# Tile 1's self-attention ahead of tile 0's last cross-attention in a two-layer decoder, ternary thresholds on VectorE, and new hand-written orders on five engines

## The chip, the cores and the metric

The kernel runs on the 8 cores of one Trainium2 chip. Each core does one of the 8 sequences of the batch by itself; nothing is exchanged. The metric is the device time of the slowest core in microseconds (us), and the time of a kernel is the median over its runs.

## What is computed

The input of a core is x (256 x 128), a context (512 x 128) and a mask. Six blocks are added to x one after the other, each on a layer norm of x:

```python
x = x + L0_attn(ln(x))          # 16 heads of 8, causal linear attention, phi = elu + 1, out = num / (den + 1e-6)
x = x + L0_xattn(ln(x), ctx)    # 16 heads of 8, softmax over 512 masked keys
x = x + L0_ffn(ln(x))           # 8 experts of 128 x 128, the best 2 by a softmax gate
x = x + L1_attn(ln(x))          # 16 heads of 8, causal softmax within a window of 128 keys back
x = x + L1_xattn(ln(x), ctx)    # 8 heads of 16, attn = softmax(s) - sigmoid(lambda) * softmax(s - 1); layer norm; relu FFN of 512; layer norm
x = x + L1_ffn(ln(x))           # up (512), gelu, down (128), both with ternary weights and rms-normed input
```

softmax(s) and softmax(s - 1) are equal, so the factor of L1_xattn is 1 - sigmoid(lambda) = 1 / (1 + exp(lambda)). A ternary weight is sign(w) where |w| > alpha, with alpha half the mean of |w|, else 0; the kernel computes it as w + (t - w).

## The kernel before

The 256 rows are two tiles of 128, t = 0 and t = 1. The attention blocks are numbered p = 0 to 3 (0 the linear one, 1 and 3 the cross-attentions, 2 the windowed self-attention). "2.1" below is block 2 of tile 1. Tile 1's blocks 0 and 2 need keys and values of tile 0, but nothing of tile 0's block 3.

A block p = 1, 2, 3 of a tile goes like this:

- take (`take(p, t)`): VectorE takes mean and variance (L998 to L1000), GpSimd the inverse root (L321), VectorE writes the normed rows (L1010), TensorE turns them (L469), ScalarE keeps the turned rows (L851), TensorE projects (L630), ScalarE and VectorE split the query into three bf16 parts (L915, L1108 to L1112), and TensorE stacks the parts into a head layout (L640), kept by ScalarE (L923).
- maxima: TensorE multiplies scores (L516), VectorE takes each row's maximum (L1055 for p = 1, L1057 otherwise). A unit is 128 x 512 scores. GpSimd splits the negated maxima (L450 to L452), TensorE turns them (L536), VectorE adds them to the queries (L1067), which is the "shift".
- exponentials: TensorE multiplies again with the shifted queries (L569 to L577), ScalarE exponentiates (L900). There are 64 units in all; `RUNS` gives the order of the blocks, and with it the numbers of the units.
- value sums (AV): TensorE (L601).
- tail (`tail(p, t)`): ScalarE keeps the sums (L905), TensorE turns them (L611), VectorE divides (L1077 to L1088), TensorE turns (L615), ScalarE keeps (L908), TensorE projects (L619), VectorE adds to x (L1098, for p = 3 L1095).

`layers(t)` is what follows block 3: layer norm ln1, FFN (L701, L716), layer norm ln2 (L1165), norm "last", the ternary `up` (L701), gelu (L985), `down` (L731), and the sum of squares of the gelu'd values by TensorE (L736), whose root scales the product of `down` at the end: VectorE L1288, GpSimd L430, VectorE L1291, L1292, L1294, then the output DMA by SP (L291).

GpSimd makes the ternary weights in ten operations of 128 x 512 (L391 to L399), `up` and then `down`, from the threshold `alpha` (VectorE, L1037, out of the sums that TensorE makes at L828).

The keys of blocks 1 and 3 go to DRAM and back: SP stores three parts (L278; the third part needs GpSimd's L410) and loads them into the head layout (L287). The first maxima product of block 1 waits for these loads.

Every engine runs its instructions in one fixed order. The steps of tile 0 (A), tile 1 (B), the context (K), preparations (P), maxima (X), turns or shifts (N), exponentials (E), value sums (V) and idle products (I) are generators; the strings in `ORDER` (L91) say by letters whose next step an engine issues:

```python
def take_turns(order, threads):
    for letter in order:
        next(threads[letter], None)
```

An idle product is a 128 x 512 bf16 product of zeros (L549), whose result nobody reads. Before the change there are 69: 2 lie ahead of 2.1's tail on TensorE and 67 from there on, 16 of them behind the last real product. `RUNS` (L42) before is (1,0), (1,1), (2,0), (3,0), (2,1), (3,1): tile 0's block 3 comes ahead of tile 1's block 2.

Of the kernel before, what the change touches and what calls it, by code (L numbers as in the profile page):

```python
# [7 lines left out]
F32 = mybir.dt.float32  # L8
BF16 = mybir.dt.bfloat16
U8 = mybir.dt.uint8  # L10
ALU = mybir.AluOpType
# [30 lines left out]
RUNS = ((1, 0), (1, 1), (2, 0), (3, 0), (2, 1), (3, 1))  # L42
# [19 lines left out]
def width_of(n):  # L62
# [12 lines left out]
PREPARED = {of: i + 1 for i, of in enumerate(("idle", "V0", "tri", "ones", "V1", "identb", "V3", "select16", "first", "V2", "K2", "window", "ternary"))}  # L75
DVE_PREPARED = {of: i + 1 for i, of in enumerate(("pair", "own_pair", "own", "K1", "K3", "select8"))}


K_LOADS = {1: 16 * 2 * PARTS, 3: 16 * PARTS}
# [13 lines left out]
        "AAAKKAAKKAABAAAAABABABBBABAABAABXXXAXBXXBNXXEEBBBXEXEXNXVXEXBXEXENXEEXENXEXEVXEXENXEXEVVANXAEEAXEAEXXEEVAXAEXN"  # L93
        "AAEXAEAAEXEVAENAEVEAAEEAXXAXVXXNBXKEBNEXBEVNEXVBENEBEEBVVABAABBBAAAIIAAAXXBXXBXXNBBXEEXBBXEXENXEEVXEXNEXEENXXE"
        "NEVVENEAEEVVVABBIBIIIIABBIIIIBBBBXXAXXXXANXIXEEAENEEIEIIEIEVVIIBIIIIIBIIBIIIAIIIIXIINIIBIIBIIBAIIIIIIIIIIAABII"
        "BIBBIIIIBIAIIIIIIEIIIVII",
    "vector":
        "PPPPPPABPABPPPPPAAAPAPPKPAPKABAABPBABBAPAPPPBABXXBXXXXNBXXXXXNXXXXXNXXXXNXXNXXAXNXAXKAXXAAXNAXAAXANAAAXXAXXNBX"
        "NXBXXNBNBBABAABBABXXXXBNBXXBXXXNXBXXNXXNXNKXNABBBABAKXXXXXXNXXANAABABBBBBABAXNABBB",
    "scalar":  # L100
        "AAPAPAAAKKAKKAKAKBKAKAKBKABKAPBEEBEEEEEEEEEBEEEEEAEAEEEAEEAEAEEEEAEKAAEEAAEAEABBEEEEBEEEEBPAABAAAABBBBBEBEEEEB"
        "EEEEEEEAEEEEPBBABBBABAEEEEEEEEEBBBABABBAB",
    "gpsimd":
        "PPPPPABPPPPPPPPKPPAPKKPBPAPPPPBPNNAPNPPNPNPPNPKANPBPANPANNNBKNPABNBPPPNNPANNNPBANNNAPBAPPAPBPBBBAB",
# [11 lines left out]
def columns_of(*widths):  # L116
    at, found = 0, {}
    for name, width in widths:
# [11 lines left out]
C_COLS, C_TOTAL = columns_of(*[(n, 1) for n in ("q0", "k0", "q1", "k1", "q2", "k2", "zero")], ("ffn1", FC))  # L130
R_COLS, R_TOTAL = columns_of(("v0", D), ("v1", D), ("o0", D), ("o1", D), ("v2", D), ("o2", D), ("ln1_g", D), ("ln1_b", D),
                             ("ln2_g", D), ("ln2_b", D), ("ffn2", D), ("gate", NE), ("lambda", 1))


def decoder(nc, x, ctxT, maskq, maskk, weights, columns, rows_in, experts_bias, out):
    with ExitStack() as ctx:
# [158 lines left out]
        def _(pool):  # L295
# [33 lines left out]
            def prepare():  # L329
                link(G.memset(ident[:], 0.0))  # L330
# [3 lines left out]
                yield  # L334
                G.memset(idle[:], 0.0).then_inc(sem("prepared"), 1)
# [52 lines left out]

                for i, name in enumerate(("up", "down")):
                    pool.wait_ge(sem("alpha_ready"), 1)  # L390
                    link(G.tensor_scalar(over[:], w(name), alpha[:, i:i + 1], None, ALU.is_gt))  # L391
                    yield
                    link(G.tensor_scalar(under[:], w(name), -1.0, alpha[:, i:i + 1], ALU.mult, ALU.is_gt))
                    yield
                    link(G.tensor_tensor(over[:], over[:], under[:], ALU.subtract))
                    yield
                    link(G.tensor_tensor(over[:], over[:], w(name), ALU.subtract))
                    yield
                    link(G.tensor_tensor(w(name), w(name), over[:], ALU.add))  # L399
                    yield  # L400
                G.memset(warm[:, 0:1], 0.0).then_inc(sem("prepared"), 1)
# [60 lines left out]
        def _(pe):  # L462
# [11 lines left out]
            def context():  # L474

                pe.wait_ge(sem("ident_ready"), 1)
# [62 lines left out]
            def idle_products():  # L539

                pe.wait_ge(sem("prepared"), PREPARED["idle"])
                for _ in range(ORDER["tensor"].count("I")):
                    n = exp_units[0]
                    if c1_free[0]:
                        pe.wait_ge(sem("KV_ready"), 1)
                        mm(bank(C[1]), idle[:, 0:P], idle[:], start=True, stop=True)
                    else:
                        pe.wait_ge(*((sem("probs_ready"), n - 1) if n >= 2 else (sem("first_probs1"), 4)))
                        mm(bank(EB[n % 2]), idle[:, 0:P], idle[:], start=True, stop=True)  # L549
# [800 lines left out]
```

## Time and profile before

| what | us |
|---|---|
| median of 3 runs | 164.93 |
| the 3 runs | 164.95, 163.5, 164.93 |
| span of the profiled execution, slowest core | 163.1 |
| its other cores | 161.3 to 163.1 |
| busy: TensorE, VectorE, ScalarE, GpSimd | 137.9, 110.0, 73.5, 64.4 |

The profile's span runs from the first to the last instruction of a core. The profiled execution's own device time is not given with it; the median of the runs is 1.83 us above its span. PE is TensorE, PEld its weight loads, DVE is VectorE, ACT is ScalarE, POOL is GpSimd, SP is SyncE.

### The profile page before, as it was taken

The numbers are of one execution on the slowest core, as the hardware profiler recorded it, in microseconds if no ns is written. First come the engines' busy times: TensorE is split into PE (matmuls) and PEld (weight loads), VectorE is DVE, ScalarE is ACT, GpSimd is POOL, SyncE is SP. The second block draws the span as 40 slices with busy tenths as digits, with TensorE's granted clock in tenths as the row PEclk, the third lists the DMA queues.
The fourth block names the chain that finished last, engine by engine and source line by source line (L and its number), as shares of the span: only waits on it lengthen the run. The fifth ranks groups of instructions, "written<-read, shape, count | busy, mean of one in ns | idle before, by whom it ended". The sixth has DMA issues, their size and how long they took to land.

```text
span 163.1 us, 4105 instructions; the slowest of 8 cores (161.3 to 163.1 us)
## 1 busy us (share of the span) xinstructions
PE 137.7 (84%) x1494; PEld 92.3 (57%) x1494; DVE 110.2 (68%) x344; ACT 73.5 (45%) x159; POOL 64.5 (40%) x175
## 2 busy tenths in 40 slices
PE   0199986479999999999988875999976788979999
PEld 0065544246666764878764652876743455647773
DVE  6879887379887488663767659878415694762742
ACT  3076245318467455376545142786631337302420
POOL 7643557301635718130252114953502019921311
PEclk9999999969999999999999999999999999999999
DMA  5989515400000010000001900000000000000000
GB/s 121 123 217 369 211 49 137 118 2 4 0 2 4 0 38 0 4 0 4 0 0 20 177 2 0 4 0 8 0 4 0 0 0 4 0 0 0 4 16 18
DMA packets 3940, 6.77 MB, mean 42 GB/s; under 512 B 1032, under 2 KB 2960, under 8 KB 3728
## 3 DMA queue, kind: packets, MB, share of 16 engines
q1 hardware_dynamic: 3488, 6.04, 13.6%
q10 hardware_dynamic: 432, 0.46, 2.1%
q8 instruction: 12, 0.20, 0.5%
q14 instruction: 8, 0.07, 0.1%
HBM read 5.59 MB, written 0.92 MB: 40 GB/s over the span
## 4 chain that ended last, share of the span: by engine, by line
PE 60%; DVE 17%; DMA 8%; ACT 6%; issue 5%; POOL 2%; SPq 1%; DVEq 0%; POOLq 0%; ACTq 0%
PE ps L601 8%; PE ps L577 7%; PE ps L640 6%; PE ps L549 6%; PE ps L516 6%; DMA k_store<-ctx_parts 5%; PE ps L569 4%; DVE mx L1057 4%; DMA K<-k_store 4%; PE ps L691 2%; PE ps L683 2%; PE ps L701 2%; PE ps L469 2%; PE ps L571 2%; DVE junk L1055 2%
## 5 line engine op out<-in xcount | busy, mean ns | idle before, releaser
L900 ACT ACTIVATE probs<-ps 128x512 f32<-128x512 f32 (+1 forms) x64 | 35.0, 570 | 14.5 <-PE ps L577 13.2
L516 PE MATMUL ps<-K,Q 128*128 128x512 bf16 (+2 forms) x80 | 23.5, 338 | 5.3 <-DMA K<-k_store 2.2
L1055 DVE CUSTOM_DVE_ANT_0 junk<-ps,maskq_add 128x512 bf16<-128x512 f32 x32 | 21.6, 689 | 5.5 <-PE ps L516 5.2
L577 PE MATMUL ps<-Q,K 128*128 128x128 bf16 x240 | 23.2, 219 | 0.6 <-ACT probs L900 0.4
L577 PEld LDWEIGHTS ps<-Q,K 128*128 128x128 bf16 x240 | 18.2, 98 | 8.3 <-ACT probs L900 1.0
L1057 DVE TENSOR_REDUCE mx<-ps 128x1 f32<-128x512 f32 (+2 forms) x32 | 18.5, 615 | 6.1 <-PE ps L516 6.1
L321 POOL TENSOR_TENSOR roots<-mv,power 128x1 f32<-128x1 f32 x14 | 7.9, 561 | 35.1 <-DVE mv L1000 35.0
L450 POOL TENSOR_TENSOR mx<-mx 128x4 f32<-128x4 f32 x20 | 4.0, 198 | 42.4 <-DVE mx L1057 27.3
L549 PE MATMUL ps<-idle 128*128 128x512 bf16 x69 | 18.0, 380 | 0.1
L601 PE MATMUL ps<-probs,V 128*32 128x128 f32 x480 | 16.0, 275 | 0.3 <-ACT probs L900 0.3
L851 ACT COPY hT<-ps 128x128 f32<-128x128 f32 x14 | 3.6, 266 | 25.6 <-PE ps L469 25.6
L516 PEld LDWEIGHTS ps<-K,Q 128*128 128x128 bf16 x80 | 7.8, 100 | 11.6 <-DVE mx L1057 4.0
L601 PEld LDWEIGHTS ps<-probs,V 128*32 128x32 f32 x480 | 12.2, 109 | 2.6 <-ACT probs L900 1.4
L640 PE MATMUL ps<-parts,sel_q 128*128 128x128 bf16 x144 | 11.1, 227 | 2.5 <-DVE parts L1112 1.2
L569 PE MATMUL ps<-maskk_add,identb 128*128 128x512 bf16 x32 | 12.2, 380 | 0.2
L640 PEld LDWEIGHTS ps<-parts,sel_q 128*128 128x128 bf16 x144 | 9.2, 102 | 4.4 <-issue 3.1
L469 PE MATMUL ps<-ident,hn 128*128 128x128 f32 x10 | 3.5, 353 | 8.9 <-DVE hn L1010 8.8
L923 ACT CAST Q<-ps 128x512 bf16<-128x512 f32 x12 | 7.0, 585 | 6.4 <-PE ps L640 6.0
L549 PEld LDWEIGHTS ps<-idle 128*128 128x128 bf16 x69 | 6.8, 102 | 5.1 <-ACT probs L900 0.4
L1067 DVE TENSOR_TENSOR Q<-Q,ps 128x256 bf16<-128x256 bf16 (+1 forms) x20 | 6.2, 311 | 4.9 <-PE ps L536 4.7
L905 ACT COPY OT<-ps 128x256 f32<-128x256 f32 x8 | 3.0, 372 | 10.3 <-PE ps L601 4.7
L469 PEld LDWEIGHTS ps<-ident,hn 128*128 128x128 f32 x10 | 1.6, 156 | 10.5 <-issue 7.2
(207 smaller groups left out, 280.9 us busy)
## 6 DMA issues: line engine op xcount, KB each, us to landing
W<-weights_dram SPq DMA_DIRECT2D x2, 512.0 KB, 12.6
W<-weights_dram SPq DMA_DIRECT2D x1, 896.0 KB, 11.1
k_store<-ctx_parts SPq DMA_DIRECT2D x6, 128.0 KB
rows<-rows_dram SPq DMA_DIRECT2D x1, 516.5 KB, 13.7
K<-k_store SPq DMA_DIRECT2D x2, 192.0 KB
K<-k_store SPq DMA_DIRECT2D x3, 128.0 KB, 6.8
K<-k_store SPq DMA_DIRECT2D x1, 384.0 KB, 5.2
cT<-ctxT_dram ACTq DMA_DIRECT2D x1, 256.0 KB, 3.6
```

Of the source, the lines that this page charges most:

```text
L321: G.tensor_tensor(roots[:, t, 0:1], mv[:, t, 2:3], power[:, 0:1], ALU.pow).then_inc(sem(f"root_ready{t}"), 1)
L469: T_.transpose(bank(C[t])[:, 0:P], src[:, t, :], ident[:]).then_inc(sem(f"turned{t}"), 1)
L516: ins = mm(dst[:, i * keys:(i + 1) * keys], Q[p][:, a, tile_of(t)], K[p][:, b, 0:keys], start=p != 2, stop=True, skip_group_check=True)
L549: mm(bank(EB[n % 2]), idle[:, 0:P], idle[:], start=True, stop=True)
L569: mm(dst, identb[:], maskk_add[:, :, tile_of(t)], start=True, stop=False, skip_group_check=True)
L577: ins = mm(dst[:, at:at + P], K[p][:, b, tile_of(kt)], Q[p][:, a, tile_of(t)], start=p == 3 and kt == 0, stop=True, skip_group_check=True)
L601: ins = mm(dst[32 * j:32 * j + 32], V[p][:, kt, 4 * g + j, :], probs[:, unit % PROBS, at:at + P], start=g == 0 and kt == 0, stop=g + 2 >= ...
L640: ins = mm(bank(dst)[:, i * P:(i + 1) * P], sel_[:, part, lo + i, :], parts[t][:, part, what, :], start=part == 0 and i == 0, stop=part == ...
L900: A.activation(probs[:, n % PROBS, 0:width_of(n)], bank(EB[n % 2])[:, 0:width_of(n)], ACT.Exp, scale=SCALE[FOURS[q][0]]).then_inc(sem("pro ...
L923: A.copy(Q[p][:, 4 * i:4 * i + 4, tile_of(t)], bank(C[t] if p == 2 or i else OUT[t]).rearrange("p (a q) -> p a q", a=4)).then_inc(sem(f"q_ ...
L1055: ins = V_.tensor_tensor_reduce(junk[:, n % 2, :], b, maskq_add[:, t, :], 1.0, NEG_EXP, ALU.add, ALU.max, to)
L1057: ins = V_.tensor_reduce(to, b.rearrange("p (h k) -> p h k", h=len(heads)), AX.X, ALU.max)
```

## The change

1. `RUNS` puts (2, 1) ahead of (3, 0). All five engines' orders are new. In the stretch that this concerns TensorE issued, before: 3.0's take, 3.0's maxima with 2.1's take between them, 3.0's exponentials with 2.1's maxima between them, 2.1's exponentials and value sums, then the tails of 3.0 and 2.1, 3.1's take. Now: 3.0's and 2.1's takes in turns, 2.1's maxima, 2.1's exponentials with 3.0's maxima between them, 2.1's value sums with the first exponentials of 3.0, 2.1's tail with the last four exponentials of 3.0 and its value sums, then 3.1's take with 3.0's tail in it.
2. The ternary weights move to VectorE, in halves of 256 columns and four operations a half (one fused), 16 operations of 128 x 256. They lie between other steps from tile 1's maxima of block 1 to the tail of 3.1; the very last lies right behind the division of 3.1's tail. `up` waits for all four halves.
3. Shorter tails: block 0's 1e-6 is added by ScalarE's copy (a bias column), block 3's factor 1 / (1 + exp(lambda)) goes into the values V3 early on, and the division of blocks 0 to 2 is one operation instead of two.
4. `down` and the sum of squares are issued in halves, in the order down 0, squares 0, squares 1, down 1. On VectorE, tile 1's squares come ahead of tile 0's last sum, which comes ahead of tile 1's.
5. 40 idle products: 5 ahead of the first maxima product, 6 from there to the end of tile 1's experts, 6 to the turn of 3.1's take, 23 from there on, one behind the last squares and none behind the last real product. Those ahead of the first real context product write another bank.
6. Tile 0's `up` and gelu come ahead of tile 1's ln1 turn. GpSimd does `ones` and one more clearing of values ahead of the first two roots.

```diff
-RUNS = ((1, 0), (1, 1), (2, 0), (3, 0), (2, 1), (3, 1))
+RUNS = ((1, 0), (1, 1), (2, 0), (2, 1), (3, 0), (3, 1))
...
-                for i, name in enumerate(("up", "down")):
-                    pool.wait_ge(sem("alpha_ready"), 1)
-                    link(G.tensor_scalar(over[:], w(name), alpha[:, i:i + 1], None, ALU.is_gt))
-                    yield
-                    link(G.tensor_scalar(under[:], w(name), -1.0, alpha[:, i:i + 1], ALU.mult, ALU.is_gt))
-                    yield
-                    link(G.tensor_tensor(over[:], over[:], under[:], ALU.subtract))
-                    yield
-                    link(G.tensor_tensor(over[:], over[:], w(name), ALU.subtract))
-                    yield
-                    link(G.tensor_tensor(w(name), w(name), over[:], ALU.add))
-                    yield
...
+                dve.wait_ge(sem("alpha_ready"), 1)
+                for i, name in enumerate(("up", "down")):
+                    for piece in range(TERNARY_PIECES):
+                        at = slice(piece * (FF // TERNARY_PIECES), (piece + 1) * (FF // TERNARY_PIECES))
+                        link(V_.tensor_scalar(under[:, at], w(name)[:, at], -1.0, alpha[:, i:i + 1], ALU.mult, ALU.is_gt))
+                        yield
+                        link(V_.scalar_tensor_tensor(over[:, at], w(name)[:, at], alpha[:, i:i + 1], under[:, at], ALU.is_gt, ALU.subtract))
+                        yield
+                        link(V_.tensor_tensor(over[:, at], over[:, at], w(name)[:, at], ALU.subtract))
+                        yield
+                        V_.tensor_tensor(w(name)[:, at], w(name)[:, at], over[:, at], ALU.add).then_inc(sem("ternary_ready"), 1)
+                        yield
...
-                pe.wait_ge(sem("prepared"), PREPARED["ternary"])
+                pe.wait_ge(sem("ternary_ready"), 2 * TERNARY_PIECES)
                 wide("up", t)
...
+                def down(half):
+                    pe.wait_ge(sem(f"gelu_done{t}"), half + 1)
+                    for n in (2 * half, 2 * half + 1):
+                        ins = mm(bank(C[t])[:, 0:D], hidden[:, t, n, :], w("down", n * D, D), start=n == 0, stop=n == FC - 1, skip_group_check=True)
...
+                down(0)
+                yield
+                sum_squares(0)
+                yield
+                sum_squares(1)
+                yield
+                down(1)
...
-                A.copy(OT[:, t, :], bank(OUT[t])[:, 0:S]).then_inc(sem(f"ot_kept{t}"), 1)
+                src = bank(OUT[t])[:, 0:S]
+                (A.copy(OT[:, t, :], src) if p else A.activation(OT[:, t, :], src, ACT.Identity, bias=c("den_eps"))).then_inc(sem(f"ot_kept{t}"), 1)
...
                 if p == 3:
-                    ins = V_.tensor_copy(dst[:, :, :, 0:hd], vb)
+                    dve.wait_ge(sem("keep_ready"), 1)
+                    ins = V_.tensor_scalar(dst[:, :, :, 0:hd], vb, keep[:], None, ALU.mult)
...
                 if p == 3:
-                    dve.wait_ge(sem("keep_ready"), 1)
                     link(V_.reciprocal(r[:, :, 0], o[:, :, 16]))
-                    link(V_.tensor_scalar(r[:, :, 0], r[:, :, 0], keep[:], None, ALU.mult))
...
-                    den = o[:, :, 8:18:9]
-                    if p == 0:
-                        link(V_.tensor_scalar(r, den, DEN_EPS, None, ALU.add))
-                        link(V_.reciprocal(r, r))
-                    else:
-                        link(V_.reciprocal(r, den))
-                    for s, at in enumerate(V_AT):
...
+                    link(V_.reciprocal(r, o[:, :, 8:18:9]))
+                    ins = V_.tensor_tensor(An[:, t, :].rearrange("p (s n e) -> p s n e", s=2, e=8), o[:, :, 0:18].rearrange("p n (s e) -> p s n e", s=2)[:, :, :, 0:8],
+                                           r.rearrange("p n s -> p s n").unsqueeze(3).to_broadcast([P, 2, 8, 8]), ALU.mult)
```

## Rows read from the trace of the kernel before

**Rows 1.** Page, parts 1, 2 and 5: busy time, TensorE's clock in 40 slices, exponentials

```profile
PE 137.9 (85%) x1494; PEld 92.6 (57%) x1494; DVE 110.0 (67%) x344; ACT 73.5 (45%) x159; POOL 64.4 (40%) x175
...
PEclk9999999659999999999999999999999999999999
...
L900 ACT ACTIVATE probs<-ps 128x512 f32<-128x512 f32 (+1 forms) x64 | 35.0, 570 | 14.3 <-PE ps L577 13.0
```

**Rows 2.** Cores: span and mean granted TensorE clock

```profile
core 1: 163.1 us, clock 0.979
...
die 1 (median of its cores): 161.7 us, clock 1.000
```

**Rows 3.** Stages of core 1: stretch, length, then busy us of each engine, PEclk

```profile
31.60:41.00 9.40, 8.05 (x54) 4.65 (x55) 7.83 (x26) 4.30 (x9) 2.09 (x8) 0.71 0.01 3
...
93.10:104.30 11.20, 8.04 (x81) 5.59 (x81) 9.19 (x25) 4.23 (x10) 4.81 (x8) 1.00 0.04 7
104.30:119.30 15.00, 14.85 (x249) 11.22 (x245) 9.26 (x21) 10.75 (x20) 7.09 (x19) 1.00 0.01 3
119.30:128.20 8.90, 6.09 (x45) 3.60 (x46) 4.09 (x17) 2.02 (x6) 1.16 (x2) 1.00 0.00 0
```

**Rows 4.** Core 1, timeline: first maxima product, and a norm of block 1's tail

```profile
31.61 1.01 PE L516 MATMUL ps<-K,Q 128*128 128x512 bf16 x2 [0.19 <-ACT Q L923]
...
60.57 0.34 DVE L1010 TENSOR_SCALAR hn<-X,mv,roots 128x128 f32<-128x128 f32 x1
```

**Rows 5.** Core 5, timeline: the same two instructions

```profile
31.20 0.59 PE L516 MATMUL ps<-K,Q 128*128 128x512 bf16 x2 [0.45 <-issue]
...
58.76 0.34 DVE L1010 TENSOR_SCALAR hn<-X,mv,roots 128x128 f32<-128x128 f32 x1
```

**Rows 6.** Core 3, waits in 29 to 36 us: the first maxima product

```profile
PE ps L516 <- DMA K<-k_store: 2.2, 1, 2.2
```

**Rows 7.** Core 1, chain that ended last: 2.1's third part; 2.1's tail to 3.1's maxima

```profile
100.99 0.80 DVE parts L1112
...
119.34 0.38 ACT OT L905
...
124.00 0.36 DVE qn L1010
...
128.67 2.50 DVE mx L1057 x4
```

**Rows 8.** Core 1, the same chain: twelve stack products at either clock; one group's value sums

```profile
33.91 1.28 PE ps L640 x12
...
44.35 0.67 PE ps L640 x12
...
108.23 1.01 PE ps L601 x32
```

**Rows 9.** Core 1, timeline of the end: division of 3.1, last squares, last output

```profile
141.68 1.30 DVE L1078 TENSOR_SCALAR rden<-rden,keep 128x8 f32<-128x8 f32 x1
141.69 1.26 POOL L399 TENSOR_TENSOR W<-W,over 128x512 f32<-128x512 f32 x1
...
157.98 0.95 PE L736 MATMUL ps<-ones,squares 128*128 128x1 f32 x8
158.97 0.16 DVE L1288 TENSOR_SCALAR rms<-ps 128x1 f32<-128x1 f32 x1 [1.28 <-PE ps L736]
...
160.17 0.35 DVE L1294 SCALAR_TENSOR_TENSOR X<-ps,rms,X 128x128 f32<-128x128 f32 x1
```

**Rows 10.** Groups by form, core 1: first and last of five GpSimd ternary operations; VectorE at 128 x 256

```profile
L391 POOL TENSOR_SCALAR over<-W,alpha 128x512 f32<-128x512 f32 x2 | 3.1, 1568 | 0.0
...
L399 POOL TENSOR_TENSOR W<-W,over 128x512 f32<-128x512 f32 x2 | 2.5, 1267 | 0.0
...
L1230 DVE TENSOR_SCALAR qf_own<-qf,own 128x256 f32<-128x256 f32 x2 | 0.6, 348 | 0.0
...
L1285 DVE TENSOR_TENSOR squares<-hidden 128x256 f32<-128x256 f32 x4 | 1.5, 421 | 0.4 <-ACT hidden L985 0.4
```

More of the change, by code:

```diff
@@ L74 @@
 CTX_N = {1: 1, 3: 2}
-PREPARED = {of: i + 1 for i, of in enumerate(("idle", "V0", "tri", "ones", "V1", "identb", "V3", "select16", "first", "V2", "K2", "window", "ternary"))}
+PREPARED = {of: i + 1 for i, of in enumerate(("idle", "V0", "tri", "ones", "V1", "identb", "V3", "select16", "first", "V2", "K2", "window"))}
 DVE_PREPARED = {of: i + 1 for i, of in enumerate(("pair", "own_pair", "own", "K1", "K3", "select8"))}
+TERNARY_PIECES = 2
 K_LOADS = {1: 16 * 2 * PARTS, 3: 16 * PARTS}
@@ L329, in prepare @@
             def prepare():
+                G.memset(idle[:].bitcast(F32), 0.0).then_inc(sem("prepared"), 1)
                 link(G.memset(ident[:], 0.0))
@@ L543, in idle_products @@
                     n = exp_units[0]
-                    if c1_free[0]:
+                    if in_front[0]:
+                        mm(bank(EB[0]), idle[:, 0:P], idle[:], start=True, stop=True)
+                    elif c1_free[0]:
                         pe.wait_ge(sem("KV_ready"), 1)
@@ L548, in idle_products @@
                         pe.wait_ge(*((sem("probs_ready"), n - 1) if n >= 2 else (sem("first_probs1"), 4)))
-                        mm(bank(EB[n % 2]), idle[:, 0:P], idle[:], start=True, stop=True)
+                        mm(bank(EB[n % 2]), idle[:, 0:P], idle[:], start=not mask_laid[0], stop=not mask_laid[0], skip_group_check=True)
                     yield
-            exp_units, c1_free = [0], [False]
+            exp_units, c1_free, in_front = [0], [False], [True]
+            mask_laid = [False]
             def exponentials():
@@ L721, in layers, with sum_squares @@
                 turned_kept("last", t)
[L722 removed]
+                pe.wait_ge(sem("ternary_ready"), 2 * TERNARY_PIECES)
                 wide("up", t)
                 yield
[L726 to L737 removed]
+                def down(half):
+                    pe.wait_ge(sem(f"gelu_done{t}"), half + 1)
+                    for n in (2 * half, 2 * half + 1):
+                        ins = mm(bank(C[t])[:, 0:D], hidden[:, t, n, :], w("down", n * D, D), start=n == 0, stop=n == FC - 1, skip_group_check=True)
+                    if half:
+                        ins.then_inc(sem(f"down_out{t}"), 1)
+                def sum_squares(half):
+                    pe.wait_ge(sem(f"gelu_done{t}"), 2)
+                    pe.wait_ge(sem(f"squared{t}"), half + 1)
+                    for n in (2 * half, 2 * half + 1):
+                        ins = mm(bank(OUT[t])[:, 0:1], squares[:, t, n, :], ones[:, 0:1], start=n == 0, stop=n == FC - 1, skip_group_check=True)
+                    if half:
+                        ins.then_inc(sem(f"squares_out{t}"), 1)
+                pe.wait_ge(sem(f"rows_ready{t}"), NORM_N["ln2"])
+                down(0)
+                yield
+                sum_squares(0)
[3 more added lines that the diff above has]
+                down(1)
                 yield
@@ L1030, in context @@
             def context():
-                for p in (1, 3):
-                    dve.wait_ge(sem("v_proj"), CTX_N[p])
-                    values(p, bank(EB[1]))
-                    yield
-                dve.wait_ge(sem("magnitude_sums"), 1)
-                V_.tensor_scalar(alpha[:], bank(C[0])[:, S:S + 2], 0.5 / (D * FF), None, ALU.mult).then_inc(sem("alpha_ready"), 1)
+                dve.wait_ge(sem("v_proj"), CTX_N[1])
+                values(1, bank(EB[1]))
                 yield
```

63 lines of the change are left out of this document (28 added, 35 removed).

## Prediction

> **What bounds the kernel now.** I read the page first, then the cores, the stages of the slowest core, the chain that ended last, and last the timelines where the chain waits. TensorE is busy 85% of the span and VectorE 67% [rows 1], but that is a mean over stages with different limits. From 104.3 to 119.3 us TensorE is busy 14.85 of 15.0 us: there it is the bound. Around it are two stages where nobody is full: 93.1 to 104.3 (TensorE 8.04 of 11.2 us) and 119.3 to 128.2 (6.09 of 8.9, part of it idle products) [rows 3]. The second is a pure chain: 2.1's sums are kept at 119.34, its normed rows for 3.1 end at 124.36 (124.00 + 0.36), and the first maxima of 3.1 start at 128.67 [rows 7]. From there to the end the chain stays one of waits, tile 1 alone with tile 0's FFN beside it.
>
> A third limit shows only when cores are compared. Core 1 ran at 163.1 us with a mean clock of 0.979, the median of the undisturbed die at 161.7 with 1.000 [rows 2]. In 31.6 to 41.0 core 1 was granted 0.71 [rows 3], so part of it at 1.2 instead of 2.4 GHz. From the first maxima product to the same norm core 1 takes 60.57 - 31.61 = 28.96 us [rows 4], core 5 takes 58.76 - 31.20 = 27.56 us [rows 5]: the slow clock costs 1.4 us there. Before the fall TensorE had stood waiting. On core 3 the reason is seen: 2.2 us for the keys' DMA [rows 6].
>
> **The change, term by term.** All terms are against the profiled execution, span 163.1 us; the median of the runs, 164.93, lies 1.83 above, and I add that back at the end.
>
> *Order of 2.1 and 3.0: -2.2.* The total of products, maxima and exponentials is the same, so I take the last value sums ahead of 3.1 to end near 119.3 as now. What changes is what lies beside 2.1's tail. Today its 5.0 us from 119.34 to 124.36 [rows 7] have only idle products beside them. Then, six exponentials of 3.0 (0.57 us each [rows 1]) and the last group's value sums (1.01 [rows 8]) follow 2.1's last sums: 3.4 + 1.0 = 4.4 us of cover. Against that the tail queues behind exponentials on ScalarE and behind two ternary operations on VectorE, about 1 us by the same durations; and if TensorE and not ScalarE sets the pace, the cover is 3.4. So 1.6 to 2.6 us stay open; I take 2.3 and a gain of 2.7. Of this 0.5 is given back: VectorE's order has tile 0's ln1, whose root comes from GpSimd, ahead of 3.1's first maximum, and by the 4.3 us that this stretch takes today (124.36 to 128.67) it will be late by about half a microsecond. The bounds are 0 (see the second rival) and the whole 5.0.
>
> *Before it: 0, within 1.* 2.1's maxima can't start until 3.0's and 2.1's stack products are both done, some 36 to 60 products; twelve take 0.67 [rows 8]. That costs up to 3 us of start. The 3.2 us that TensorE stands in 93.1 to 104.3 today [rows 3] take most of it up, since both takes now fill each other's gaps.
>
> *3.1's division: -1.3.* L1078 takes 1.30 us at 141.68, beside GpSimd's L399 of 1.26 that starts with it [rows 9]; on eight columns this is a stall, not work. Both are gone: the factor sits in V3, the ternary work is not on GpSimd. After it the reciprocal and the product are next to each other, and ScalarE's copy is late as before. The Trainium skill ("SBUF — State Buffer", Who interferes with whom) has VectorE and GpSimd share one pair of ports, which the first to come holds for its whole instruction; by this rule, the trace agrees (1.30 against a neighbour of 1.26).
>
> *Other stalls behind GpSimd: -0.35.* The third part of 2.1's query takes 0.80 on the chain [rows 7] where an operation of 128 x 256 takes 0.42 [rows 10].
>
> *Halves at the end: -0.45.* The eight squares products end 1 us after 157.98, and the sum L1288 follows [rows 9]. With the first half issued while the second is still being squared, the last squares product comes some 0.7 us earlier. Tile 0's last sum (three operations, 0.35 for the large one as in L1294 [rows 9]) now stands between and gives back 0.25. Bounds: 0 and -0.8. From the last output at 160.52 to the span's end is 2.6 us of DMA; that stays. The 16 idle products behind the last real product hide beside it, so dropping them is worth nothing.
>
> *Ternary on VectorE: +0.5.* Per half: one tensor_scalar (0.35) and three of 0.42 [rows 10], 1.61 us; four halves are 6.4 us. They take off ten GpSimd operations of 1.27 to 2.0, 14.7 us in all, of which [rows 10] shows the first and the last of five groups. VectorE stands 5.7 us in 104.3 to 119.3 and 4.8 in 119.3 to 128.2 [rows 3], and most of the 16 lie where it waits for a root or a turn. The bounds are 0 and 6.4; I take 0.5, near the lower end, since TensorE is the full engine. The cover goes where a ternary operation stands ahead of a maximum or a shift whose product is ready: then the next two maxima products queue behind it, and the exponentials behind those.
>
> The Trainium skill ("GPSIMD Engine Reference", Key points) calls VectorE about twice as fast elementwise. By that, 14.7 us would become an estimated 7.3; by the rows it is 6.4. The sum uses the rows.
>
> *Front: 0, and the clock: -0.7.* GpSimd's reordering and block 0's shorter division bring the queries of block 1 some 0.5 us forward. On core 3 the keys' DMA is last anyway [rows 6], so on the slowest cores it buys nothing. What is worth something is the clock: eight idle products now lie around the first maxima. If they hold it at 2.4 GHz, the 1.4 us of [rows 4, 5] go; but none stands directly ahead of the first maxima product, where the DMA wait is. I take half, 0.7; the ends are 0 and 1.4.
>
> Sum: 163.1 - 2.2 - 1.3 - 0.35 - 0.45 + 0.5 - 0.7 = 158.6 us of span, and with 1.83 a time of 160.4 us. Its own range is 158.5 to 162.3.
>
> **Rivals.**
>
> *The clock falls in the end (slower).* From 2.1's tail on there are 25 idle products instead of 67. The chain behind 119.3 holds some 15 us of real products, mostly single fp32 ones with waits between. At the slow clock twelve stack products take 1.28 instead of 0.67 [rows 8]; with 0.6 more per microsecond of these, the whole stretch at 1.2 GHz costs 9 us, to 169.4. It decides from about half the stretch on, where 4.5 us eat the gain: 165. For it: the fall at 30 us followed on a stretch with TensorE waiting. Against: six idle products stand in the longest wait, and TensorE does other real work (tile 0's up, down and squares) between. The Trainium skill ("TensorE: Matmul & The Clock Gate", What's actually happening) says that the throttled state is the default and activity releases it; by that rule thinning the idle products is the wrong way. Chance 0.09.
>
> *The new order pays nothing.* 2.1's first maxima wait for both takes and the start loses what the tail gains; then 160.4 + 2.2 = 162.6. For it: all of 3.0's maxima used to fill 93.1 to 104.3 (VectorE 9.19 of 11.2 us [rows 3]). Against: the 8.9 us stage has by far the most room. Chance 0.14.
>
> *VectorE becomes the bound.* It stood 67% busy and gets 6.4 us. If half of that lands ahead of maxima, 160.4 - 0.5 + 3.2 = 163.1. For it: its 9.19 of 11.2 us. Against: 104.3 to 119.3 has it at 62%. Chance 0.09.
>
> *The keys' DMA holds everything ahead of it and the clock is kept on all cores.* Then the other 0.7 comes, the ternary work is hidden whole, and the order gains 3.5: 160.4 - 0.7 - 0.5 - 1.3 = 157.9, or a little less. Chance 0.08.
>
> **How the numbers follow.** The forecast has 0.60, the rivals 0.09, 0.14, 0.09 and 0.08. The range 157.4 to 163.3 holds the forecast, the good case, the order that pays nothing and about half of the VectorE case. A measurement of this kernel can tell about 1% from no change, that is 163.3 to 166.6. Faster: 0.60 + 0.14 + 0.08 + some of VectorE = 0.85. Same: 0.09, from VectorE and from a clock that is slow half the way. Slower: 0.06, the rest of the clock case.
>
> **What would show it.** Right: no L1078 and no VectorE operation over 1 us behind 100 us; 2.1's tail beside exponentials of 3.0; the first maxima of 3.1 near 126 instead of 128.7; from the last value sums of 3.1 to the last output 1.7 us less than today; at most 0.4 us from ternary operations on the chain. Wrong: a granted clock under 1 behind 120 us; VectorE over 95% in a stage with TensorE under 90%; the last value sums ahead of 3.1 after 121; or the first maxima of block 1 later than now on every core.

## The result and the profile after

The changed kernel takes 156.72 us (median of 4 runs, 156.61 to 157.20) where the kernel before takes 164.77 (163.50 to 164.95): a ratio of 0.9527, 95% interval 0.9486 to 0.9568. It is 8.0 us faster. The forecast of 160.4 us had the sign and missed the size: the gain is 1.8 times the one forecast, and the time lies under the range. Medians and ranges leave out runs in which one die's cores ran longer at a lower clock, or which took over 1.5% more than the fastest of the same kernel.

The page of the profile after, with the parts that answer to [rows 1], and its cores, which answer to [rows 2]:

```profile
span 154.8 us, 4049 instructions; the slowest of 8 cores (153.7 to 154.8 us)
...
PE 132.6 (86%) x1465; PEld 88.7 (57%) x1465; DVE 114.2 (74%) x350; ACT 73.6 (48%) x159; POOL 50.8 (33%) x164
...
PEclk9999999999999999999999999999999999999999
```
```profile
core 6: 154.8 us, clock 0.998
```

Three things are to be seen. GpSimd went from 64.4 to 50.8 us and VectorE from 110.0 to 114.2. The dip of the clock at 30 us is gone on every core (1.00 on all eight from 28 to 36 us). And TensorE is busy 5.3 us less, with 40 idle products in its order instead of 69, while the span fell by 8.3: 3.0 us of waiting have gone as well.

To see where, I cut both traces at instructions that both have: the starts of VectorE's additions behind each block (y p.t), its first maximum, the combination of the experts (moe t, of tile t), and the last addition and multiplication of each tile. The stretches are the same on all cores to 0.05 us while the clock is 1.00, so the differences can be read one by one. The slowest core of each profile:

| stretch | before, core 1 | after, core 6 | difference | forecast |
|---|---|---|---|---|
| start to the first maximum | 32.55 | 32.84 | +0.29 | 0 |
| to y 1.0 | 26.25 | 25.13 | -1.12 | -0.7 (clock) |
| y 1.0 to moe 1 | 34.54 | 32.73 | -1.81 | not priced |
| moe 1 to the first maximum of 3.1 | 35.33 | 32.63 | -2.70 | -2.05 |
| first maximum of 3.1 to y 3.1 | 15.91 | 14.08 | -1.83 | -1.3 |
| y 3.1 to the last output | 15.59 | 15.03 | -0.56 | -0.45 |
| last output to the end of the span | 2.93 | 2.36 | -0.57 | 0 |
| sum | 163.1 | 154.8 | -8.3 | -4.5 |

The middle, which the forecast passed over, is nearly half of the 3.8 us that are missing. The two kernels' stages from the first maximum to moe 1 (cut at y 1.0, moe 0 and y 1.1), on cores that kept the clock and whose traces have all their products (core 6 of each; columns as in [rows 3]), before and then after:

```profile
32.55:57.66 25.11, 23.15 (x305) 15.77 (x305) 19.98 (x67) 15.13 (x28) 11.40 (x40) 1.00 0.02 5
57.66:67.36 9.70, 9.45 (x92) 6.37 (x90) 7.52 (x32) 3.86 (x9) 4.41 (x14) 1.00 0.02 7
67.36:81.37 14.01, 13.69 (x225) 11.16 (x223) 8.62 (x27) 9.00 (x20) 2.66 (x13) 1.00 0.01 2
81.37:92.20 10.83, 9.35 (x87) 6.01 (x85) 7.25 (x30) 4.00 (x12) 3.66 (x9) 1.00 0.37 74
```
```profile
32.84:57.97 25.13, 24.26 (x313) 16.03 (x312) 22.06 (x72) 13.93 (x28) 9.29 (x35) 1.00 0.01 3
57.97:66.70 8.73, 8.73 (x89) 6.17 (x88) 7.37 (x29) 3.54 (x9) 2.65 (x11) 1.00 0.01 2
66.70:81.45 14.75, 14.37 (x231) 11.63 (x231) 10.30 (x32) 9.56 (x22) 5.72 (x23) 1.00 0.29 54
81.45:90.70 9.25, 8.82 (x81) 5.54 (x80) 6.47 (x27) 3.16 (x10) 1.57 (x5) 1.00 0.01 2
```

TensorE's busy time is nearly the same, 55.64 and 56.19 us; the 0.55 more are six idle products. What it stood is not: 4.01 us in 59.65, and 1.67 us in 57.86. So 2.3 us of waiting have gone from a stretch in which the page already showed TensorE at 9 nearly throughout.

At the seam that the change is named after, TensorE's timeline of core 6, and then the chain of waits, which answers to [rows 7]:

```profile
113.60 0.44 PE L600 MATMUL ps<-ident,OT 128*128 128x128 f32 x2
114.17 0.89 PE L566 MATMUL ps<-Q,K 128*128 128x128 bf16 x8
114.89 0.28 PE L604 MATMUL ps<-ident,An 128*128 128x128 f32 x1
...
115.70 0.44 PE L608 MATMUL ps<-W,AT 128*128 128x128 f32 x2
...
116.36 1.95 PE L590 MATMUL ps<-probs,V 128*32 128x128 f32 x64
```
```profile
122.25 0.60 POOL roots L321
...
122.94 0.36 DVE qe L1161
...
123.33 1.90 DVE mx L1061 x3
```

L600, L604 and L608 are the three steps of 2.1's tail; between them stand the exponentials (L566) of 3.0, and behind them its value sums. From the last sums kept (118.38) to the first maximum of 3.1 it is now 4.95 us, before it was 9.33. Against that ScalarE takes these sums up 27.7 us behind moe 1 instead of 26.0. The net is the -2.70. The small price foreseen is there too: the root of tile 0's ln1 at 122.25, and its product L1161 ahead of the first maximum.

### The profile page after: what moved, and what is told of

Its sections match the earlier page's. It is cut to its first block, busy times and chain, and to the rows that moved or that the text cites. A ratio compares the mean times of both kernels' runs of the same rounds, so it can differ in the third digit from the quotient of the medians.

```text
span 154.8 us, 4049 instructions; the slowest of 8 cores (153.7 to 154.8 us)
## 1 busy us (share of the span) xinstructions
PE 132.6 (86%) x1465; PEld 88.7 (57%) x1465; DVE 114.2 (74%) x350; ACT 73.6 (48%) x159; POOL 50.8 (33%) x164
## 4 chain that ended last, share of the span: by engine, by line
PE 61%; DVE 17%; issue 10%; ACT 5%; POOL 3%; DMA 2%; POOLq 0%; DVEq 0%; ACTq 0%
PE ps L590 8%; PE ps L502 7%; PE ps L566 7%; PE ps L629 4%; PE ps L558 4%; PE ps L787 3%; DVE hn L1011 3%; POOL roots L321 2%; DVE mx L1061 2%; PE ps L680 2%; DMA X<-x_dram 2%; DVE junk L1059 2%; PE ps L499 2%; PE ps L560 2%; PE ps L470 2%
## 5 line engine op out<-in xcount | busy, mean ns | idle before, releaser
L502 PE MATMUL ps<-K,Q 128*128 128x512 bf16 (+2 forms) x80 | 22.5, 328 | 2.5 <-DVE mx L1061 1.0
L566 PE MATMUL ps<-Q,K 128*128 128x128 bf16 x240 | 23.5, 219 | 1.2 <-ACT probs L900 0.5
L566 PEld LDWEIGHTS ps<-Q,K 128*128 128x128 bf16 x240 | 17.7, 98 | 10.0 <-ACT probs L900 1.9
L590 PE MATMUL ps<-probs,V 128*32 128x128 f32 x480 | 16.8, 276 | 0.0
L629 PE MATMUL ps<-parts,sel_q 128*128 128x128 bf16 x144 | 10.4, 219 | 1.2 <-DVE parts L1108 0.6
L537 PE MATMUL ps<-idle 128*128 128x512 bf16 x34 | 10.7, 380 | 0.1
L629 PEld LDWEIGHTS ps<-parts,sel_q 128*128 128x128 bf16 x144 | 8.6, 98 | 2.6 <-issue 1.8
L1011 DVE TENSOR_SCALAR hn<-X,mv,roots 128x128 f32<-128x128 f32 x10 | 6.0, 598 | 1.2 <-POOL roots L321 1.1
L305 POOL MEMSET V<- 128x512 f32 (+1 forms) x12 | 5.5, 479 | 0.1
```

What stands on the lines that cost most here:

```text
L502: ins = mm(dst[:, i * keys:(i + 1) * keys], Q[p][:, a, tile_of(t)], K[p][:, b, 0:keys], start=p != 2, stop=True, skip_group_check=True)
L537: mm(bank(EB[n % 2]), idle[:, 0:P], idle[:], start=not mask_laid[0], stop=not mask_laid[0], skip_group_check=True)
L566: ins = mm(dst[:, at:at + P], K[p][:, b, tile_of(kt)], Q[p][:, a, tile_of(t)], start=p == 3 and kt == 0, stop=True, skip_group_check=True)
L590: ins = mm(dst[32 * j:32 * j + 32], V[p][:, kt, 4 * g + j, :], probs[:, unit % PROBS, at:at + P], start=g == 0 and kt == 0, stop=g + 2 >= ...
L629: ins = mm(bank(dst)[:, i * P:(i + 1) * P], sel_[:, part, lo + i, :], parts[t][:, part, what, :], start=part == 0 and i == 0, stop=part == ...
L1011: V_.tensor_scalar(dst[:, t, :], src[:, t, :], mv[:, t, 0:1], roots[:, t, 0:1], ALU.subtract, ALU.mult).then_inc(sem(f"rows_ready{t}"), 1)
```

## The experiments

Besides the two kernels 13 more ran. "Above" means above the changed kernel, by medians; the stretches are those of the table.

**The middle in the old order.**
```
# after, orders of all four engines from the first maxima of block 1
# to moe 1 sorted as in before; vector, the first letters of it:
- "...BXBXXXXXNXXXXNBXXXNXXXXXXNXXXKNXX..."
+ "...BXXBXXXXNBXXXXXNXXXXXNXXXXNXXNXXA..."
```


> The kernel after, but with the order of before on all four engines from the first maxima of block 1 to the bias of tile 1's experts; the last third and the end keep the new order. Theory A (the 1.84 us that the changed kernel wins between the norm behind tile 0's block 1 and the bias of tile 1's experts come from the new order of the middle): norm behind 1.0 to tile 1's experts back from 32.7 to some 34.5 us, time some 1.8 us above the changed kernel, about 158.5. Theory B (they come from the shorter divisions of the tails and from GpSimd and VectorE no longer meeting in the ternary work): the stretch stays at 32.7 to 33.2 us and the time within 0.5 us of the changed kernel. Of the last third neither expects a change: 46.7 us from tile 1's experts to the norm behind 3.1.

159.82 us (159.55 to 160.03), 3.1 above. From the first maximum to moe 1 it takes 60.21 us against 57.86, that is 2.35 more, and 0.3 more to y 2.1; on core 6 the granted clock falls to 0.57 in 97 to 101 us as well, which makes that core the slowest (158.2 us). TensorE is as busy (core 1, 56.41 us) and stands 3.80 us, nearly the 4.01 of the kernel before. The stage from y 1.0 to moe 0 takes 10.47 us instead of 8.73:

```profile
57.01:67.48 10.47, 9.94 (x95) 6.61 (x94) 8.71 (x34) 4.18 (x10) 4.41 (x14) 1.00 0.01 2
```

Theory A holds: the gain of the middle is the order's. The old order is even 0.5 us slower here than in the kernel before. VectorE's ternary work now lies in it, which may be the reason; no run shows it.

**3.0 ahead of 2.1 again.**
```
-RUNS = ((1, 0), (1, 1), (2, 0), (2, 1), (3, 0), (3, 1))
+RUNS = ((1, 0), (1, 1), (2, 0), (3, 0), (2, 1), (3, 1))
# and the orders from moe 1 to the first maxima of 3.1 as in before
```


> The kernel after, but 3.0 ahead of 2.1 again (RUNS and the orders of all four engines from tile 1's experts to the first maxima of 3.1 as before), the ternary work on VectorE, the factor in V3 and the halves at the end kept. From tile 1's experts to the norm behind 3.1 before took 51.25 us, after 46.71. Theory A (the order brings the 2.7 - 0.5 = 2.2 us of the forecast and the division of 3.1 another 1.3): this kernel stands 2.2 us above the changed one, 48.9 us in the stretch, time 158.9. Theory B (the order is worth more than I took, up to the whole 5.0 us of 2.1's uncovered tail less what VectorE adds): 3 to 4.5 us above, 49.7 to 51.2 us in the stretch, time 160 to 161. Theory C (the gain came from GpSimd's absence, not from the order): within 1 us of the changed kernel.

163.44 us, 6.7 above, more than any theory had. The stages of core 0 tell why the size can't be believed:

```profile
119.00:124.00 5.00, 1.99 (x7) 1.21 (x7) 2.35 (x10) 1.00 (x4) 1.13 (x2) 0.64 0.00 0
124.00:129.00 5.00, 4.34 (x30) 2.97 (x31) 2.55 (x7) 0.65 (x2) 0.00 (x0) 0.67 0.00 0
```

TensorE did 1.99 us of work in five, and the granted clock fell to 0.64 and 0.67, partly 1.2 GHz, on all cores. I had taken the idle products out with the new order. So again with those of before in the stretch:

> 3.0 ahead of 2.1 as in the last such kernel (6.7 us above the changed one), which had few idle products behind 2.1's sums and showed a granted clock of 0.64 and 0.67 in 119 to 129 us; here the idle products of before stand in that stretch, as many and at the same places. So it prices the order alone. Theory A (order about 2.2, the rest of the 6.7 was the clock): clock 1.0 and 2.2 to 3 us above the changed kernel. Theory B (the order is worth the whole uncovered tail): clock 1.0 and 4 to 5 us above, the stretch from tile 1's experts to the norm behind 3.1 at 50.7 to 51.7 us against 46.71. Theory C (it is the order's own waits that let the clock fall): clock still under 0.9, over 6 us.

161.22 us (160.43 to 161.48), 4.5 above, and the clock at 1.00 in this stretch. Moe 1 to y 3.1 takes 50.80 us against 46.71: undone alone, the order is worth 4.09, where the forecast had 2.2. Of the 4.09, 3.49 lie ahead of the first maximum of 3.1 and 0.60 behind it. TensorE in that stretch, core 0:

```profile
118.83 0.33 PE L604 MATMUL ps<-ident,An 128*128 128x128 f32 x1 [0.68 <-DVE An L1084]
...
119.84 1.03 PE L537 MATMUL ps<-idle 128*128 128x512 bf16 x4
...
122.19 0.33 PE L454 MATMUL ps<-ident,qn 128*128 128x128 f32 x1 [1.11 <-DVE qn L1011]
```

The places of 3.0's products hold idle ones and waits. Theory B holds; of the 6.7 us some 2 were the clock.

**The long divisions.**
```
-  dve.wait_ge(sem("keep_ready"), 1)
-  ins = V_.tensor_scalar(dst..., vb, keep[:], None, ALU.mult)
+  ins = V_.tensor_copy(dst..., vb)
# tail, p == 3: the product of rden and keep again; else: two products of An
```


> The kernel after with the long divisions: 1/(1+exp(lambda)) multiplied in the tails of 3.0 and 3.1 again instead of in V3, and two products of 128 x 8 x 8 in place of one of 128 x 2 x 8 x 8 in the tails of blocks 0, 1 and 2; orders and everything else as after. Theory A (the 1.30 us of L1078 were a stall behind GpSimd, not the work of the instruction): with no GpSimd work of that length beside it the multiplication takes 0.1 us or less and the time rises by 0.1 to 0.5 us in all, five to six tails on the path with 0.1 each. Theory B (the instruction and the second product are themselves dear): 1 us or more, and over 0.5 of it in the stretch from the last maxima of 3.1 to the norm behind it.

158.24 us, 1.5 above. The product of 3.0's and 3.1's reciprocals with the factor, on core 1:

```profile
L1081 DVE TENSOR_SCALAR rden<-rden,keep 128x8 f32<-128x8 f32 x2 | 0.5, 232 | 0.1
```

With no GpSimd work beside it, the multiplication that took 1.30 us [rows 9] takes 0.23. So 1.07 of the 1.30 was a stall, as theory A says, but 0.23 is dearer than the 0.1 that I gave it. Its places: 0.43 us up to y 1.0, 0.26 and 0.26 in the tails of 3.0 and 3.1, 0.17 between tile 1's last addition and tile 0's last output, 0.1 elsewhere: 1.2 in all. That is above theory A's 0.5, and theory B's half microsecond in one place is not there either: the cost is spread over the tails.

**The ternary work back on GpSimd**, first at its old places in the new orders, then with before's orders behind the first maxima of 3.1 as well:
```
+  link(G.tensor_scalar(over[:], w(name), alpha[:, i:i + 1], None, ALU.is_gt))
...
+  G.tensor_tensor(w(name), w(name), over[:], ALU.add).then_inc(sem("ternary_ready"), 2)
```


> The kernel after with the ternary work back on GpSimd, five operations of 512 columns for each weight at the places that they had before, none on VectorE; order of the blocks, V3 and halves as after. Theory A (shared port: VectorE's operations beside GpSimd's long ones stall by 0.5 to 1.3 us, in three to six places on the path): 1.5 to 3 us above the changed kernel, with norm and maxima operations of VectorE over 1 us behind 93 us. Theory B (the port costs nothing that is not hidden, since the 6.4 us of VectorE are saved at the same time): within 0.7 us of it.

160.03 us, 3.3 above, a little over theory A.

> The ternary work on GpSimd again as in the last such kernel (3.3 us above the changed one, of which 2.0 were between the last sum of tile 0 and the norm behind 3.1, since TensorE stood waiting for the thresholded weights), but from the first maxima of 3.1 on with the order of before on all four engines, idle products too (without the 16 behind the last real one). Theory A (most of the 3.3 was an order that did not fit GpSimd's pace): 1 to 2 us above the changed kernel, clock 1.0. Theory B (VectorE's stalls behind GpSimd are the price): 3 us or more with VectorE operations of the end at 0.8 to 1.3 us.

159.88 us, 3.2 above, so the order was not to blame. At clock 1.00 (core 7) the stretches are 0.7 us longer to y 2.1, 0.65 to the last sum of tile 0, 0.7 to y 3.1, 0.2 at the end: 2.3 us; the rest is the clock, lower on five cores. VectorE and GpSimd on core 7, four lines of their two timelines:

```profile
96.54 1.36 DVE L1122 TENSOR_TENSOR parts<-rest,parts 128x256 bf16<-128x256 f32 x1
134.68 1.30 DVE L1175 SCALAR_TENSOR_TENSOR X<-centred,roots,X 128x128 f32<-128x128 f32 x1 [0.51 <-DVE centred L1170]
```
```profile
96.32 1.30 POOL L395 TENSOR_TENSOR over<-over,under 128x512 f32<-128x512 f32 x1
134.56 1.27 POOL L395 TENSOR_TENSOR over<-over,under 128x512 f32<-128x512 f32 x1
```

These VectorE operations start just behind a long one of GpSimd and end 0.1 to 0.3 us behind it: 1.36 instead of 0.42, 1.30 instead of 0.35, together 1.9 us. GpSimd's own queue is a second cause. The root of tile 0's last norm, whose input is there at 136.78, comes up only when the next long operation is done:

```profile
135.91 1.29 POOL L397 TENSOR_TENSOR over<-over,W 128x512 f32<-128x512 f32 x1
137.27 0.70 POOL L320 TENSOR_TENSOR roots<-mv,power 128x2 f32<-128x2 f32 x1
```

In pool_ternary too, the 2.0 us ahead of y 3.1 are not TensorE waiting for the thresholded weights, as the expectation says. Its wait of 2.45 us is for 3.1's division (L1094), which on VectorE stood behind this root and an operation held up for 1.21 us. Theory B holds in the main, with 2.3 us instead of 3; how the 2.3 us divide between stalls and late roots was not tried.

**No ternary work at all.**
```
-  pe.wait_ge(sem("ternary_ready"), 2 * TERNARY_PIECES)
-  for i, name in enumerate(("up", "down")):   # vector, all 16 operations
```


> The kernel after without the ternary work at all: it leaves out the comparison of up and down with their thresholds, and multiplies with the weights as they are. Prices the 6.4 us on VectorE. Theory A (hidden, as the forecast's +0.5 took it): 0.2 to 0.7 us less than the changed kernel. Theory B (VectorE is the bound in 104 to 119 us and every microsecond counts): 2 us or more. Theory C (nothing of it on the path): within 0.2 us.

156.42 us, 0.3 under the changed kernel: 0.13 between moe 0 and y 1.1, 0.25 between moe 1 and y 2.1. Theory A holds; 7 us of work on VectorE cost 0.4.

**The idle products**, taken out of the front and the middle, put behind the end, and the same two edits made in the kernel before:
```
- tensor "AIAIAKKAAKK...BBIBABIAB...XXIXAXBIXBIXN..."
+ tensor "AAAKKAAKK...BBBABAB...XXXAXBXBXN..."
```


> The kernel after without its eleven idle products ahead of the last take of tile 0 (eight in the front around the first maxima, three further on). Theory A (they are what keeps TensorE's clock at 2.4 GHz behind 25 us): granted clock about 0.7 in 25 to 34 us on some or all cores, 1.1 to 1.4 us longer from the first maxima of block 1 to the norm behind 1.0. Theory B (the front's new order closes the gap by itself, the products do nothing): clock 1.0 on every core, time within 0.3 us, or less where the products stood in the way.

158.31 us, 1.6 above. Core 7 from 28 us (first fence), and core 1, which kept its clock:

```profile
28.00:32.00 4.00, 3.31 (x20) 2.58 (x20) 2.37 (x10) 0.83 (x3) 0.16 (x1) 0.64 0.30 94
32.00:36.00 4.00, 2.76 (x17) 1.40 (x15) 2.60 (x10) 1.54 (x2) 1.27 (x3) 0.50 0.00 0
```
```profile
28.00:32.00 4.00, 2.65 (x20) 1.71 (x20) 2.80 (x11) 1.24 (x4) 0.48 (x1) 1.00 0.43 115
```

Six of eight cores ran at a mean of 0.963 or 0.978. From the first maximum to y 1.0 core 7 takes 26.42 us, core 1 24.92: the fall costs 1.5 us, and the products themselves (25.13) 0.2. Theory A. The Trainium skill ("TensorE: Matmul & The Clock Gate", What's actually happening) says that activity releases the throttle. Here the traces agree as far as they go: from 32 to 36 us, 0.50 on six cores without the idle products, 1.00 on all eight with them. But cores 1 and 6 kept 1.00 without them too.

> The kernel after with 16 idle products behind the last real one, as before had them. The forecast had dropping them worth nothing, since they lie beside the last output's DMA. Theory A (that holds): the same time within 0.2 us. Theory B (they hold up the program's end): 0.3 to 0.6 us more, all of it behind the last VectorE instruction.

157.67 us, 0.95 above. In the trace 0.78 of it lie behind the last output's start (3.14 us to the end of the span, against 2.36), and the stretches ahead are as in the changed kernel. Theory B, and more than it gave. Core 1:

```profile
152.01 3.62 PE L538 MATMUL ps<-idle 128*128 128x512 bf16 x16
...
152.73 0.35 DVE L1305 SCALAR_TENSOR_TENSOR X<-ps,rms,X 128x128 f32<-128x128 f32 x1
```

The last idle product ends at 155.63 and the span at 155.9: the idle products, not the output's DMA, end the program.

> The kernel before with two edits of idle products alone: eight more around block 1's first maxima, as the changed kernel has them, and the 16 behind the last real product gone. Theory A (both are worth what the changed kernel lost without them, 1.3 us of clock on the cores that fell and 0.8 us at the end): no fall of the clock at 30 us on any core, last VectorE operation to the end of the span down from 2.7 to 2.9 to 2.1 us, together 1.5 to 2 us faster than before (162.8 to 163.2). Theory B (they only helped in the new orders): within 0.5 us of before.

164.04 us, a ratio of 0.9963 (0.9936 to 0.9989): 0.7 us and not 1.5 to 2. In the profiled execution core 6 fell all the same (26.29 us to y 1.0), and core 3 kept its clock (25.10). Over all runs, though, the fall became rare: a mean clock under 0.992 on 7 of 80 cores in ten runs, against 41 of 104 in the thirteen runs of the kernel before beside them. Five of the ten have no such core and still take 163.41 to 164.20 us, for the kernel before has cores at full clock with spans up to 162.7 us against 163.4 for the slowest. So in the old front the products mostly hold the clock, and that is worth only 0.7 us. Why the new front holds it on every core is not settled by these runs.

The last output to the end stays at 2.6 to 3.0 us without the 16 products, as it was with them. The trace of the kernel before shows why they cost nothing there (core 1):

```profile
158.79 3.61 PE L549 MATMUL ps<-idle 128*128 128x512 bf16 x16
```

They end 2.23 us behind the start of the last output's operation (160.17 [rows 9]), and the span ends 2.92 behind it. In the changed kernel the last real product comes later against the last output, and they end 2.90 behind. What ends the kernel before, and why that takes longer than the 2.36 us of the changed one, stays open.

**The halves undone.**
```
-  down(0)
-  yield
-  sum_squares(0)
+  down(0)
+  down(1)
...
```


> The kernel after with down and the squares whole again, each in one step, down ahead of the squares. Theory A (the halves bring the 0.45 us of the forecast at the end): from the norm of the last sum of tile 1 to its end 0.4 to 0.8 us more, time 0.5 us above the changed kernel. Theory B (the end's gain of 0.54 us comes from something else, the idle products or the order of VectorE): within 0.2 us.

157.35 us (156.66 to 157.74), 0.6 above, though the runs of the two kernels overlap. The traces are clear: from tile 0's last output to tile 1's it takes 2.19 us instead of 1.76 on every core. That is 0.43, the term of the forecast.

**A mended order.** Three norms of the changed kernel were still stalled, here the second (core 6, VectorE and GpSimd):

```profile
27.33 1.17 DVE L1011 TENSOR_SCALAR hn<-X,mv,roots 128x128 f32<-128x128 f32 x1 [0.24 <-POOL roots L321]
```
```profile
27.27 1.15 POOL L395 TENSOR_TENSOR ctx_parts<-ctx_key,ctx_parts 128x512 bf16<-128x512 f32 x1
```
```
# clear_values: V1's second and later tiles wait for tile 1's first norm
+  if p == 1 and t == 1:
+      pool.wait_ge(sem("rows_ready1"), 1)
# gpsimd order: 'k3 split' ahead of 'root 1.0', first half of the second window ahead of 'nm 1.1 g3'
```


> The changed kernel with GpSimd's order mended at the three places where a norm of VectorE (128 x 128, 0.35 us elsewhere) still takes 1.44, 1.17 and 0.94 us beside GpSimd: the clearing of block 1's values waits for tile 1's first norm, the split of block 3's keys goes ahead of the root of 1.0, and the clearing of the second window goes ahead of the root of 2.0. Theory A (a norm beside a long GpSimd operation is a stall, all three on the chain): the three take 0.35 us, and the time is 1.5 to 2.5 us less than the changed kernel, 154.2 to 155.2. Theory B (the first norm waits for something else anyway, the context's keys or the DMA): 0.5 to 1 us less. Theory C (a norm over 0.9 us is slow by itself): the three stay as they are, no gain.

155.86 us (155.17 to 156.69), and one more run of 158.52. So both were timed again in turns, with one more version:

> The changed kernel once more, as the yardstick of this call. By the first measurement 156.7 us and 0.9527 of before; every theory expects that within 0.5 us, and the segments of its trace within 0.05 us of the first trace.

> The changed kernel with GpSimd's order mended at the three stalled norms, once more. Theory A (the stalls are on the path, as the segments showed: 1.1 us to tile 1's block 0, 0.57 us between tile 0's experts and the norm behind 1.1): 1.1 to 1.7 us less than after_again. Theory B (the front's gain is taken back by the keys' DMA on the slowest core): 0.6 to 1.1 us less.

> no_stalls with two more edits: GpSimd splits block 1's keys ahead of its casts of the selectors of 16 (the split's input was there 1.4 us before it was taken up), and the two idle products at the end of the middle stage are gone. Theory A (the keys' DMA holds the front on the slowest cores): the wait of 1.3 us of the first maxima product for it goes, the first maxima start at 1.7 us behind tile 1's block 0 on every core instead of 1.7 to 2.3, and 0.2 us more from the idle products: 0.5 to 0.8 us less than no_stalls_again. Theory B (the DMA ends when it ends, its store waits for something else): 0.2 us less, from the idle products alone.

After_again: 156.91 us (156.10 to 157.20), ratio 0.9536 (0.9501 to 0.9572). No_stalls_again: 155.81 (155.30 to 156.13, and one more run of 158.19), ratio 0.9470 (0.9429 to 0.9512). All norms are back at their price (groups of L1013, core 0):

```profile
L1013 DVE TENSOR_SCALAR hn<-X,mv,roots x10: 342/346/355, 6.0 to 145.0; 128x128 f32<-128x128 f32 x10
```

It is 1.1 us faster than the changed kernel and the best version of the study, though the two intervals overlap a little. The stretches show the gain too: moe 0 to y 1.1 takes 14.16 us instead of 14.75. On core 4 of the first run the first maxima then waited 1.3 us for the keys' DMA, which takes part of the gain back. No_stalls_2 meant to mend that and took 158.47 us, 2.7 slower. Core 6, four lines of three engines:

```profile
15.32 1.16 POOL L397 TENSOR_TENSOR ctx_parts<-ctx_key,ctx_parts 128x512 bf16<-128x512 f32 x1
15.36 1.25 DVE L1204 CAST sel_q<-ident 128x128 bf16<-128x128 f32 x1
...
17.08 0.73 DVE L1027 TENSOR_SCALAR V<-ps,keep 128x512 f32<-128x512 f32 x1
17.96 1.13 PE L789 MATMUL ps<-qf_own,kf 32*128 32x512 f32 x4 [0.98 <-DVE V L1027]
```

The split of the keys, now earlier, met a cast of VectorE (1.25 us, the five others of that line on this core take 0.22 to 0.27) and made block 3's values late. TensorE waited 0.98 us, and behind this wait the clock fell (0.54 in 20 to 24 us, 0.50 in 24 to 28, 0.68 in 28 to 32; 156.4 us of span). On core 5 it fell too, but only from 32 us on and without this wait. One to three cores of each run show a mean clock of 0.967 to 0.984. Theory A is seen on five of the eight cores, where the first maxima start at 1.7 us; cores 1, 4 and 5 still wait 0.9 to 1.8 us for the keys' DMA. The two idle products gone shorten y 1.1 to y 2.0 from 6.99 to 6.78. But the time is that of the slowest core, and by it the version is worse than the changed kernel; neither theory had that.

## Why the forecast held in parts and missed in size

The range was missed since 3.8 us of the span's 8.3 were not in the sum: 1.8 in the middle, 0.65 from moe 1 to the first maximum of 3.1, 0.5 behind that, 0.4 up to y 1.0 (the clock), 0.1 in the last norms and sums and 0.6 behind the last output, less 0.3 at the start.

- **"Order of 2.1 and 3.0: -2.2"** had the mechanism and the wrong size. Undone alone, at clock 1.00, it is 4.09 us, 3.49 of them ahead of 3.1's first maximum. The six exponentials of the cover are there, but I had one group's sums (1.01 us) beside them where all 64 value products of 3.0 stand (1.95), and I left out that 3.0's own tail then lies under 3.1's queries. From the last sums kept to the first maximum of 3.1 it is 4.4 us less, not 2.2. The giveback by ln1's root is there.
- **"Before it: 0, within 1"** missed: the last sums ahead of 3.1 come 1.7 us later behind moe 1. That is part of why only 2.70 of the two terms show in the table.
- **Nothing was priced for 41 to 93 us.** This is the step that failed outright: I read the new orders as a matter of two blocks, though the diff rewrites all four strings. The order of the middle is worth 1.8 us in the table, 2.35 undone alone. TensorE stood 4.0 us there, and I never added that up.
- **3.1's division, -1.3:** right in cause, 1.30 against 0.23, and the step itself is gone. The stretch won 0.5 us more, all of it behind tile 0's last sum (8.65 us from there to y 3.1 before, 6.84 after). In the kernel before, the chain ran through idle products among the last exponentials of 3.1, which I had not priced; after, its exponentials stand together:

```profile
136.67 0.39 PE ps L549
137.06 0.22 PE ps L577 x4
137.28 0.59 PE ps L549 x2
...
138.09 0.27 PE ps L549
```
```profile
132.35 0.40 PE ps L566 x4
132.75 1.89 PE ps L590 x64
```

  That these products make the whole 0.5 us was not tried by itself.
- **Other stalls, -0.35:** too low. The ternary work on GpSimd costs 2.3 us in the new orders at full clock, late roots included, and 3.2 to 3.3 in time. The Trainium skill ("SBUF — State Buffer", Who interferes with whom) says that a VectorE instruction with two SBUF inputs contends with a GpSimd instruction that reads SBUF; the trace agrees in 1.36 for 0.42 and 1.30 for 0.35, both of them such instructions. I had applied the rule to the division and to one line of the chain.
- **Ternary on VectorE, +0.5:** 0.4 measured, though the work itself is 7 us and not 6.4. Halves, -0.45: 0.43 measured.
- **Clock, half of 1.4:** the fall is gone on every core, 1.12 us on the slowest. Half was a guess between two ends.
- **"Dropping the 16 is worth nothing":** true of the kernel before, where they end 0.7 us ahead of the span on core 1. In the changed kernel they would cost 0.8 us, since its last real product stands later.
- **Rivals.** The clock didn't fall in the end (on some cores only behind the last real product). Its price was read low: 1.28 us for 0.67 is 0.9 more per microsecond, not 0.6. VectorE didn't become the bound (9.55 of 14.0 us in 105 to 119), and the order paid. The good case had the right causes in part and stopped at 3.5 for the order. Two parts were not undone by themselves: tile 0's `up` ahead of tile 1's ln1 turn, and GpSimd's reordering ahead of the first roots.

The single prices (2.35, 4.09, 1.2, 2.3, 1.3 for the clock, 0.4 and 0.8) add up to some 12.5 us where the change wins 8. They are not additive: each kernel undoes one part in orders made for the others, and several let the clock fall.

## What to carry to other kernels

When a diff replaces written-out orders, price every stage by the time that the full engine stands in it, not only the seam that the change is named after. When work leaves GpSimd, list every VectorE operation of the trace above the usual time of its form, and see which of them the chain passes through: each is a stall that may go. The trace of the kernel before had, besides the division, a norm of tile 0 at 138.43 us (1.31 us) and one at 7.19 us (2.03 us). And when a step is undone for a test, keep the idle products beside it, or the clock is what gets measured.

## What the chip showed beside that

A stall behind GpSimd is not limited to one of its instructions. In the changed kernel one norm took 1.44 us beside three fills of 0.5 us each, issued back to back:

```profile
6.54 1.44 DVE L1011 TENSOR_SCALAR hn<-X,mv,roots 128x128 f32<-128x128 f32 x1 [0.32 <-POOL roots L321]
```
```profile
6.45 1.45 POOL L305 MEMSET V<- 128x512 f32 x3
```

The same wait of TensorE, 0.98 us on core 6 and 0.99 on core 0 in one execution, was followed by a fall of the clock on one core and not on the other. An average over cores hides this; the time follows the slowest.
